# Second attention: the mix of eight heads split into two halves with a wait each

### What is the reference?

```python
q = (hidden_states @ wq.T).reshape(B, S, HEADS, HEAD_DIM).transpose(0, 2, 1, 3)
k = (hidden_states @ wk.T).reshape(B, S, HEADS, HEAD_DIM).transpose(0, 2, 1, 3)
v = (hidden_states @ wv.T).reshape(B, S, HEADS, HEAD_DIM).transpose(0, 2, 1, 3)
scores = jnp.einsum('bhqd,bhkd->bhqk', q, k) / scale
scores = scores + _rel_bias(rel_pos, S)[None, None]
attn = jax.nn.softmax(scores, axis=-1)
ctx = jnp.einsum('bhqk,bhkd->bhqd', attn, v)
ctx = ctx.transpose(0, 2, 1, 3).reshape(B, S, HIDDEN)
return ctx @ wo.T
```

### What was edited?

`mix` is cut into `mix_half`, which waits for the copies of its own four heads, and the increment of `mixed2` stays with the second half. In slot 4 the first half is issued between the second and the third turn, with the two waits on buffers that stood ahead of the mix; the second half stays where the mix was. In the other slots the two halves follow each other.

```diff
+                def mix_half(i, g, half):
+                    pe.wait_ge(probT_taken, H2 * i + 8 * g + 4 * half + 4)
+                    for kt in range(2):
+                        for j in range(4):
+                            h = 8 * g + 4 * half + j
+                            at = TWO * h - (D2 + 1) * half
+                            m = pe.matmul(ps[32 * j:32 * j + TWO, SHARED_BANK, 0:S], vp2[:, kt, at:at + TWO], probT(h)[:, kt, :],
+                                          start=half == 0 and kt == 0, stop=half == 1 and kt == 1,
+                                          skip_group_check=True, tile_position=(0, 32 * j))
+                    if half:
+                        m.then_inc(mixed2, 1)
+
                 def mix(i, g):
                     if g == 0:
                         pe.wait_ge(vp_ready[2], i + 1)
-                    pe.wait_ge(probT_taken, H2 * i + 8 * g + 8)
                     for half in range(2):
...
+                        mix_half(i, g, half)
...
+                        if q == 4:
+                            if left:
+                                pe.wait_ge(split_ready[2], 4 * (i + 1) + 2)
+                            pe.wait_ge(o_copied[2], 4 * i + 1)
+                            mix_half(i, 1, 0)
...
-                            if left:
-                                pe.wait_ge(split_ready[2], 4 * (i + 1) + 2)
-                            pe.wait_ge(o_copied[2], 4 * i + 1)
-                            mix(i, 1)
+                            mix_half(i, 1, 1)
```

### What does the profiler show before the change?

How to read it: one execution, slowest core, us unless ns; L and a number is a source line. 1 busy time by engine, 2 the same in 40 slices (tenths; PEclk the granted TensorE clock), 3 DMA queues, 4 the chain that set the end, 5 groups by cost and what they waited for, 6 DMA issues and landing times.

```text
span 901.9 us, 20883 instructions
## 1 busy us (share of the span) xinstructions
PE 815.6 (90%) x7136; PEld 689.3 (76%) x7136; DVE 653.4 (72%) x2050; ACT 580.9 (64%) x1230; POOL 436.1 (48%) x733
## 2 busy tenths in 40 slices
PE   4777999999999998889999999999988998999994
PEld 3555778888888898667777777776766887999984
DVE  5988789889894555778888787888785552465447
ACT  2788858678686433677777777777765233366646
POOL 0346543323243120676766767676754356344423
PEclk9999999999999999899999999999999899999998
DMA  6101220210000010101021120101013112344434
GB/s 211 52 20 49 71 83 13 83 48 1 25 25 24 25 47 13 52 22 29 23 61 32 43 65 22 52 22 41 23 57 123 40 60 83 92 121 130 125 141 181
DMA packets 54761, 54.86 MB, mean 61 GB/s; under 512 B 17953, under 2 KB 48929, under 8 KB 54658
## 3 DMA queue, kind: packets, MB, share of 16 engines
q1 hardware_dynamic: 51250, 44.18, 16.7%
q0 software_dynamic: 3408, 9.34, 2.9%
HBM read 32.85 MB, written 20.65 MB: 59 GB/s over the span
## 4 chain that ended last, share of the span: by engine, by line
PE 69%; DVE 11%; ACT 11%; issue 5%; POOL 2%; DMA 1%; another core or an unknown queue 0%; DVEq 0%; ACTq 0%; SPq 0%; POOLq 0%
PE ps L443 13%; PE ps L444 12%; PE ps L445 12%; PE ps L978 10%; PE ps L992 7%; ACT G L1568 2%; PE ps L963 2%; PE ps L676 2%; ACT G L1566 2%; PE ps L747 2%; PE ps L689 1%; DVE G L2138 1%; PE ps L729 1%; PE ps L948 1%; PE ps L1215 1%
## 5 line engine op out<-in xcount | busy, mean ns | idle before, releaser
L2522 POOL TENSOR_SCALAR_AFFINE_SELECT G<-G 128x256 f32<-128x256 f32 x128 | 77.5, 629 | 134.7 <-ACT G L1398 134.5
L1566 ACT ACTIVATE G<-ps 128x512 f32<-128x512 f32 x184 | 102.8, 602 | 49.9 <-PE ps L978 49.9
L443 PE MATMUL ps<-WU 128*128 128x256 f32 x384 | 117.1, 305 | 11.3 <-DVE wu_rows L1954 5.8
L2577 POOL TENSOR_SCALAR G<-G,small 128x256 f32<-128x256 f32 x214 | 99.4, 480 | 55.6 <-DVE small L2138 55.0
L2138 DVE CUSTOM_DVE_ANT_0 G<-ps,nb 128x256 f32<-128x256 f32 x296 | 108.3, 420 | 10.6 <-PE ps L963 9.8
L444 PE MATMUL ps<-WU 128*128 128x256 f32 x384 | 109.1, 284 | 0.0
L445 PE MATMUL ps<-WU 128*128 128x256 f32 x384 | 109.0, 284 | 0.0
L2577 POOL TENSOR_SCALAR wu_rows<-wu_rows,small 128x256 f32<-128x256 f32 x154 | 71.5, 480 | 43.0 <-DVE small L2138 42.6
L978 PE MATMUL ps<-ident,G 128*128 128x128 f32 x592 | 85.4, 283 | 4.2 <-ACT G L1566 4.2
L443 PEld LDWEIGHTS ps<-WU 128*128 128x128 f32 x384 | 73.4, 191 | 18.0 <-issue 7.7
L2138 DVE CUSTOM_DVE_ANT_0 wu_rows<-ps,nb 128x256 f32<-128x256 f32 x216 | 79.6, 420 | 7.9 <-PE ps L963 6.8
(11 more groups left out here) (260 smaller groups left out, 2395.0 us busy)
## 6 DMA issues: line engine op xcount, KB each, us to landing
xs<-G SPq DMA_DIRECT2D x8, 645.0 KB, 6.4
G<-xs SPq DMA_DIRECT2D x39, 128.0 KB
G<-x SPq DMA_DIRECT2D x17, 256.0 KB, 3.1
G<-in_x SPq DMA_DIRECT2D x16, 256.0 KB, 2.9
wu_rows<-yy SPq DMA_DIRECT2D x8, 512.0 KB, 6.9
x<-G SPq DMA_DIRECT2D x15, 256.0 KB, 2.2
wu_rows<-in_wu SPq DMA_DIRECT2D x8, 384.0 KB, 5.2
wraw<-in_wu SPq DMA_DIRECT2D x8, 256.0 KB, 2.6
```

Source lines behind the costliest of these rows:

```text
L443: pe.matmul(o, lh, rh, start=start, stop=False, skip_group_check=True)
L1566: act.activation(probT(n), halves(2 + n % 2), ACT.Exp).then_inc(probT_taken, 1)
L2522: m = pool.affine_select(out=u, in_=u, compare_op=ALU.is_ge, fill=0.0, base=0, pattern=[[0, 2], [1, P]], channel_multiplier=-1)
L2577: m = pool.tensor_scalar(p, p, -1.0, mneg[:, k:k + 1], ALU.mult, ALU.add)
```

### How fast was the old version?

| | |
|---|---|
| time, median of 3 runs (lowest, highest) | 906.15 us (905.42, 906.87) |
| profiled execution: its time, its span | 903.66 us, 901.9 us |
| mean granted TensorE clock, share of full speed | 0.981 |
| busy share of the span: TensorE / VectorE / ScalarE / GpSimd | 90% / 72% / 64% / 48% |
| second attention, one iteration (456.5 to 497.3 us) | 40.8 us |
| busy in that iteration: TensorE / VectorE / ScalarE / GpSimd | 38.62 / 34.49 / 31.06 / 27.92 us |
| mix matmuls (L992) over the kernel | 1024, first at 373.5 us, last at 689.4 us |

### Did it help?

Change in run time: -1.5%.

The changed kernel takes 892.39 us (median of 5 runs, 889.88 to 893.80) against 906.15 us (905.42 to 906.87): a ratio of 0.9849, with a 95% interval of 0.9831 to 0.9866, or 13.8 us less. That is faster than the range of the prediction allowed.

The account below looks back on a forecast made before the run. TensorE's order of work was taken to pace the second attention (40.8 us an iteration, about 38.6 matmuls). Gains of 0.45 + 0.1 + 0.2 + 0.5 = 1.25 us times eight, 10 us, less one, gave 897.5 us, range 893.5 to 902.5.

Parts of the forecast that it names:

- Slots 0 and 6: Second attention: covering the wait for the eighth head's copy keeps nearly all of it, about 0.45 and 0.5 us an iteration.
- Slot 2: Second attention: VectorE, busy since slot 1, already holds up the next scores, so only 0.1 us an iteration is kept.
- Slot 4: First half between turns delays the last two about 0.5 us; 0.73 us leaves the end: gain about 0.2 us an iteration.
- half of 1.46: Weight loads of a half mix in the second attention, taken as 0.73 us.
- The ends: First and last iterations of the second attention, where waits differ: one us taken off the 10 us gain.
- Nothing in other stages changes: Stages outside the second attention: no change in time was forecast.
- The way to end slower: Slot 4's drain exceeds 0.42 us, ScalarE holds up slot 5, VectorE eats slots 0 and 2's gains: 909 us.

### Why was the prediction wrong: it came out faster than forecast?

The forecast was 897.5 us, 8.65 less than before, with 893.5 as the lower bound. The time is 892.39. A slot below is one of the eight parts of an iteration, each with the scores of four heads; mixes stand in slots 0, 2, 4 and 6. The turns are the transposes of the probabilities. The attention's 12.5 us alone would have given 893.6 us, at the very edge of the range; 9 us were forecast for it.

**Main cause of the outcome.** In slots 0, 2 and 6 TensorE no longer stands idle for ScalarE's copy of the eighth head ahead of the mix: the first four heads have been copied a slot earlier, and their half of the mix runs during that copy. In slot 4 the wait for that copy stays, but only half of the mix is left behind it. The second attention takes 319.72 us instead of 332.24, 12.5 us less, and 319.71 in another run of the same kernel. With both halves of every mix left where the whole mix had stood, so with the separate waits alone, it took 320.10 us and the whole kernel 890.92: the waits are the cause, not the new place of slot 4's first half. Idle time ahead of weight loads of the mixes fell from 0.54 to 0.17 us in slots 0 and 6. With the wait for all eight heads put back in slots 0, 2 and 6 it was 0.49, 0.65 and 0.49 us again, and the attention took 329.06 us.

**Slots 0 and 6: the mechanism was right, the gain a little large.** That the first half covers the wait for the eighth copy is what the rows show. 0.45 and 0.5 us were forecast and 0.40 measured in each. A gap of 0.17 us stays ahead of the mix, which the forecast took as zero; 0.54 less 0.17, and 0.03 us of shorter loads, is the 0.40.

The Trainium skill (TensorEngine Tiling (Array Packing), Key Properties) says that a change of the tiling mode makes TensorE drain. The trace agrees, in that loads of whole-array transposes give way to the mix's column tiles with 0.17 us idle even where nothing is awaited, and these to other forms with 0.42. That the drain makes these times was not isolated.

**Slot 2: right for five iterations of eight.** It was forecast that VectorE takes most of it, at 0.1 us left; 0.07 to 0.14 were measured in the third to seventh iterations. With slot 2 split alone it was the same, at 0.64 us of waiting for VectorE. The forecast read the scores behind slot 2 as already waiting for VectorE. In fact they stood the same 0.42 us idle as behind other mixes, and VectorE was done 0.15 us ahead of them; in the changed kernel, where they do wait for it, it is done 0.06 us ahead. The difference, 0.09 us, is what could be gained. But the forecast took one middle iteration for all: the first, second and last gained 0.40 each, 0.9 us more in all than 0.1 would give.

**Slot 4: mis-sized, 0.44 us against 0.2.** It was right that the wait behind the last two turns of the slot stays (0.50 and 0.54). The delay of these turns came out as forecast (0.5, and 0.52 measured), but by luck: 0.73 us of loads and 0.42 of tail were counted, and 0.17 of idle time, 0.56 of loads and 0.42 of tail were measured, 1.15 us both ways. Wrong was the cost of a half: "half of 1.46", 0.73 us of loads. A half by itself took 0.56 us of loads, and from the loads' start to the next scores a whole mix takes 1.88 us and a half 0.99. So what the end of the slot loses is 0.89 us, not 0.73; the turns, now back to back, save 0.07 more. 0.89 + 0.07 - 0.52 is the 0.44. Eight times the 0.24 that was missing is 1.9 us less 0.1 for the last iteration.

**The ends: the sign was wrong, and this is the step that failed most.** One microsecond was taken off the 10 for the first and last iterations, unread. In the last iteration and behind it no other transposes stand between the last turn and the mix. The idle time there was 0.98 us, not 0.54, and slots 6 and the final mix gained 0.84 and 0.83 us, 0.9 more than two usual ones. With the 0.9 us of slot 2, the ends gave 1.8 us more, where 1 less was forecast: 2.8 us of the miss.

Together, from the 9 us forecast for the attention: 2.8 more for the ends, 1.8 more for slot 4, 1.2 less for slots 0 and 6 (eight times 0.05 and eight times 0.10), and 0.25 more in the first iteration's slot 1, is 12.65, where 12.5 was measured. That 0.25 is not the change's: the slot ran at a granted clock of 0.50 before and 0.53 after, and gained 0.14 us in the other run. The further 1.2 us between this and the medians' 13.8 lie within the interval of the ratio, 12.1 to 15.3 us. The two profiles differ by 1.0 us ahead of the attention and by 2.3, the other way, behind it.

**"Nothing in other stages changes": not contradicted.** The last stage took 211.6 us in the profile of before and 213.9 after. But it took 210.8 in the kernel with both halves of slot 4 left in place, and 213.8 with only slot 2 split. It goes with that stage's clock (0.97 in the short ones, 0.95 in the long ones), and not with what the kernels changed.

**The way to end slower did not come.** It was that a long idle time behind the half in slot 4 would delay ScalarE and hold up slot 5. The idle time there is 0.42 us, as behind a whole mix, and slot 5 kept its length of 3.77 us.

### What carries over to other kernels?

Where a group of operations waits for its last operand, a wait per part can pay when the first part is ready long before and no other engine is close behind: here 32 matmuls cut into two waits, with nothing else moved, gave 12.1 of the 12.5 us, and least where VectorE was 0.09 us from being the limit. Read each gap in every iteration before multiplying one by the count; the first iteration had one gap and the last two of 0.98 or 0.99 us where 0.50 to 0.54 was usual, and in three of eight VectorE did not take slot 2's gain. Don't halve the loads of a measured group to price a half: the group has a part that is paid once and a part that grows with the count.

### What did the runs show of the hardware?

- A half mix of 16 small matmuls by itself took 0.56 us of weight loads and the whole of 32 took 1.43 to 1.46, each with a tail of 0.42 us before the next loads. Twice the matmuls took more than twice the loads' time: in slot 0 of the changed kernel the first 8 loads of a mix took 0.14 us, the first 16 0.57, and each four more 0.21 or 0.22. The matmuls of a half were busy 1.06 us and those of a whole mix 1.92, so the second half adds 0.86 us to both. Cutting a mix into two halves far apart costs 2 times 0.98 against 1.88 us, 0.08 more, and a second idle time of 0.17 us ahead. That the matmuls hold back the later loads fits these numbers but was not isolated.

```profile
498.06 1.06 PE L989 MATMUL ps<-G 128*18 128x256 f32 x16
```

- Waits that were already satisfied moved a mix both ways. Where a mix waited for all eight heads first, and then again ahead of each half for four and for eight, it had the same last operand as before and two waits more. With all mixes but slot 4 like this, slot 2 became 0.10 to 0.12 us longer than before in most iterations (0.65 us idle where it had been 0.54), and slots 0 and 6 became 0.04 to 0.05 us shorter. In the kernel with only slot 2 split, slot 4, which has these waits there, was 0.10 to 0.12 us longer, but for the last iteration. Why it helps in one place and costs in another was not isolated.

```profile
491.20 1.46 PEld L989 LDWEIGHTS ps<-G 128*18 128x18 f32 x32 [0.65 <-DVE G L1808]
493.08 0.30 PEld L963 LDWEIGHTS ps<-RT 32*128 32x128 f32 x8 [0.42 <-DVE small L2146]
```

These are the weight loads of slot 2 in the kernel with slot 4 alone as changed.

- In the two traces of the changed kernel the attention repeats to 0.01 us, and its slots to 0.02 us, but for the first iteration's slot 1 at its low clock (0.11). The last stage varied by 3 us (210.8 to 213.9), with its clock (0.97 and 0.95). The stages ahead of the attention varied as much, 354.9 to 358.2 us, both at a granted clock of 0.98; why was not looked into.
